# Whole-number keys and values of a cross attention made during the self attention before it, and the order of the preparation changed

## The reference, cut to the stage that changes

The program is a decoder of four layers over x of 4 x 256 x 256. The change is in layer 1: a self attention, then a cross attention over a fixed context, whose queries, keys and values are rounded to whole numbers.

## Time and profile before

| what | value |
|---|---|
| median of 3 runs | 1731.22 us (1726.04 to 1736.79) |
| the profiled execution | 1731.36 us, span 1730.0 us |
| mean granted TensorE clock | 0.856 |
| busy over the span | TensorE 1436.8, VectorE 1124.7, ScalarE 793.4, GpSimd 780.1 us |
| 540 to 560 us, in the self attention's units, busy | TensorE 20.00, VectorE 9.88, ScalarE 8.04, GpSimd 13.31 us of 20 |
| preparation of the cross attention | 596.2 to 637.0 us |
| loop of the cross attention | 637 to about 850 us |

### The profile page before, as it was taken

One profiled execution on the slowest core, in us unless ns is written; L12 is line 12 of the kernel. 1 busy time (PEld: TensorE's weight loads), 2 busy tenths in 40 slices (PEclk: granted clock), 3 DMA queues, 4 the chain that ended last, 5 costly groups with the idle time before them and its releaser, 6 DMA issues. The chain is left out here.

```text
span 1730.0 us, 25286 instructions
## 1 busy us (share of the span) xinstructions
PE 1436.8 (83%) x8043; PEld 1028.6 (59%) x8046; DVE 1124.7 (65%) x2954; ACT 793.4 (46%) x1997; POOL 780.1 (45%) x1225
## 2 busy tenths in 40 slices
PE   7999988799999939999798697165777668769999
PEld 4676654688888713333477586034555445548888
DVE  6877776265555669898555636785978579953223
ACT  3444432144343448888514314456666467742110
POOL 3888861175655547766422213265555433420000
PEclk9999997899999955555598798587888879989999
DMA  7000002000000035555420000101223156300000
GB/s 273 13 7 8 1 13 104 13 1 7 7 1 1 1 68 101 95 92 87 138 86 1 1 1 28 66 38 37 50 42 45 25 129 141 63 13 0 7 6 13
DMA packets 168835, 78.88 MB, mean 46 GB/s; under 512 B 156800, under 2 KB 161280, under 8 KB 167424
## 3 DMA queue, kind: packets, MB, share of 16 engines
q1 hardware_dynamic: 168704, 77.27, 18.9%
HBM read 38.44 MB, written 1.05 MB: 23 GB/s over the span
## 5 line engine op out<-in xcount | busy, mean ns | idle before, releaser
L101 PE MATMUL banks<-normed_t,arena_a 128*128 128x256 f32 x1120 | 259.5, 388 | 5.7 <-PEq L3434 5.7
L101 PEld LDWEIGHTS banks<-normed_t,arena_a 128*128 128x128 f32 x1120 | 217.5, 195 | 37.6 <-issue 6.8
L461 POOL TENSOR_TENSOR lut_weights<-lut_weights,arena_b 128x536 f32<-128x536 f32 x128 | 179.2, 1400 | 126.0 <-DVE arena_b L451 116.8
L594 POOL TENSOR_SCALAR work<-work,small 128x256 f32<-128x256 f32 (+1 forms) x384 | 176.6, 477 | 63.9 <-DVE small L586 63.7
L101 PE MATMUL banks<-arena_a 64*128 64x512 bf16 (+1 forms) x384 | 162.7, 543 | 30.3 <-PEq L3434 18.8
L1701 ACT ACTIVATE arena_a<-banks,work 128x1024 uint8<-128x1024 f32 x128 | 154.0, 1204 | 48.1 <-DVE work L1639 41.5
L1637 DVE TENSOR_REDUCE work<-banks 128x1 f32<-128x1024 f32 x128 | 155.4, 1214 | 25.0 <-PE banks L101 25.0
L1731 POOL TENSOR_SCALAR arena_a<-arena_a 128x1024 bf16<-128x1024 uint8 x128 | 132.3, 1045 | 65.3 <-DMA arena_a<-arena_a 63.1
L107 PE MATMUL banks<-identity,work 128*128 128x128 f32 x968 | 138.9, 286 | 24.6 <-ACT work L539 10.8
L574 ACT ACTIVATE work<-banks,small 128x256 f32<-128x256 f32 (+1 forms) x258 | 114.8, 452 | 80.6 <-DVE small L561 55.6
L107 PEld LDWEIGHTS banks<-identity,work 128*128 128x128 f32 x968 | 115.5, 147 | 47.1 <-POOL work L594 23.7
(11 more groups left out here) (449 smaller groups left out, 3193.2 us busy)
## 6 DMA issues: line engine op xcount, KB each, us to landing
arena_a<-in_L3f_wg SPq DMA_DIRECT2D x8, 512.0 KB, 3.9
arena_b<-in_lut_idx SPq DMA_DIRECT2D x8, 268.0 KB, 3.5
arena_b<-in_L_wqn SPq DMA_DIRECT2D x4, 512.0 KB, 9.6
arena_b<-in_L_wo SPq DMA_DIRECT2D x4, 512.0 KB, 12.5
arena_a<-in_L_wq SPq DMA_DIRECT2D x1, 2048.0 KB, 7.5
arena_a<-in_L_wo SPq DMA_DIRECT2D x1, 2048.0 KB, 12.4
arena_a<-arena_a SPq DMA_TRANSPOSE x128, 2.5
arena_b<-in_L2f_gv SPq DMA_DIRECT2D x1, 2048.0 KB, 8.2
```

What stands on the lines that cost most here:

```text
L101: ins = t.matmul(out, lhs_t, rhs, start=start and i == 0, stop=stop and i == n - 1)
L461: g.tensor_tensor(o, o, lut_t[j % 2], ALU.add).then_inc(*summed.up(c * LUT + j))
L594: ins = g.tensor_scalar(e[:, c], e[:, c], A.rl[n % 2][:, 2 * hh + i:2 * hh + i + 1], 0.0, ALU.mult, ALU.add)
```

```diff
@@ -1311,6 +1311,53 @@
...
+    key_cut = Cut(arena_a, 8704 + NB * CB)
+    key_scale, key_whole = [key_cut.take(64) for _ in range(NB)], [key_cut.take(512, I16) for _ in range(2)]
+    sv, rv = tiny[:, 64:66], tiny[:, 66:68]
+    value_cut = Cut(W["oc4"])
+    v16 = [value_cut.take(NB * S, I16) for _ in range(KH)]
+
+    def heads(r):
+        return r.rearrange("p (h c) -> p h c", c=HD)
+
+    def each(r):
+        return bcast(r.rearrange("p (h o) -> p h o", o=1), HD)
+
+    def whole_keys_vector():
+        for b in range(NB):
+            k_, s1, r1, ki = W["k4"][:, b * CB:(b + 1) * CB], key_scale[b][:, 0:32], key_scale[b][:, 32:64], key_whole[b % 2]
+            v.tensor_reduce(s1, heads(k_), AX.X, ALU.max, apply_absolute_value=True).then_inc(*vs.up())
+            yield None
+            v.wait_ge(*vs.now())
+            v.tensor_scalar(s1, s1, 1.0 / 127.0, 1e-8, ALU.mult, ALU.max).then_inc(*vs.up())
+            v.wait_ge(*vs.now())
+            v.reciprocal(r1, s1).then_inc(*vs.up())
+            yield None
+            v.wait_ge(*vs.now())
+            v.tensor_tensor(heads(ki), heads(k_), each(r1), ALU.mult).then_inc(*vs.up())
+            yield None
+            v.wait_ge(*vs.now())
+            v.tensor_scalar(k_, ki, 127.0, -127.0, ALU.min, ALU.max).then_inc(*vs.up())
+            yield None
+            v.wait_ge(*vs.now())
+            v.tensor_tensor(heads(k_), heads(k_), each(s1), ALU.mult).then_inc(*vs.up(L1X, "keys", b))
+            yield None
+            if b % 2:
+                k = b // 2
+                v.tensor_reduce(sv[:, k:k + 1], W["vtf"][:, k * 1024:(k + 1) * 1024], AX.X, ALU.max, apply_absolute_value=True).then_inc(*vs.up())
+                yield None
+        v.wait_ge(*vs.now())
+        v.tensor_scalar(sv, sv, 1.0 / 127.0, 1e-8, ALU.mult, ALU.max).then_inc(*vs.up())
+        v.wait_ge(*vs.now())
+        v.reciprocal(rv, sv).then_inc(*vs.up(L1X, "value_scale"))
+        yield None
+
+    def whole_values_scalar(k):
+        a.wait_ge(*(yield vs, L1X, "value_scale"))
+        a.activation(v16[k], W["vtf"][:, k * 1024:(k + 1) * 1024], ACT.Identity, scale=rv[:, k:k + 1]).then_inc(*as_.up(L1X, "rounded", k))
+
     def l1_attention():
         s = "l1a"
@@ -1391,7 +1438,7 @@
...
-            back = lut_vector(chunks)
+            back, keys = lut_vector(chunks), whole_keys_vector()
@@ -1404,6 +1451,8 @@
...
+                if n >= 4:
+                    yield from some(keys, 1)
@@ -1434,6 +1483,8 @@
...
+                if n in (33, 35):
+                    yield from whole_values_scalar((n - 33) // 2)
@@ -1476,27 +1527,20 @@
...
-        qi, ki = [ca.take(512, I16) for _ in range(2)], [ca.take(512, I16) for _ in range(2)]
-        kv, kr = [ca.take(512) for _ in range(2)], [ca.take(512) for _ in range(2)]
-        sc = [ca.take(64) for _ in range(4)]
+        kr = [ca.take(512) for _ in range(NB)]
+        cq = Cut(arena_a, key_cut.at)
+        qi = [cq.take(512, I16) for _ in range(NB)]
+        kv = [W["k4"][:, b * CB:(b + 1) * CB] for b in range(NB)]
...
+        co = Cut(W["oc4"], value_cut.at)
         oc, ot = [co.take(D) for _ in range(2)], [co.take(D) for _ in range(2)]
@@ -1538,13 +1582,17 @@
...
-            for b in range(NB):
-                if b == 1:
-                    yield from norm_tensor(s, nf, last_bank, [3], by_scalar=True)
+            def queries(b):
                 t.wait_ge(*(yield xt_a, s, b))
                 for i in range(TB):
                     ins = products(t, banks[4 + b].f[:, i * D:(i + 1) * D], with_row(xt, b, i, lambda k: W["wq4"][:, k * D:(k + 1) * D], W["bq4"]))
                 ins.then_inc(*ts.up(s, "q", b))
+
+            yield from queries(0)
+            yield from norm_tensor(s, nf, last_bank, [3], by_scalar=True)
+            yield from queries(1)
+            yield from queries(2)
+            yield from queries(3)
             for k in range(KH):
@@ -1587,31 +1635,9 @@
...
-            for b in range(NB):
+            def whole_queries(b):
                 f = HD ** -0.5
-                s1, r1 = sq[:, b * 32:(b + 1) * 32], sc[b][:, 32:64]
+                s1, r1 = sq[:, b * 32:(b + 1) * 32], key_scale[b][:, 32:64]
...
@@ -1621,13 +1647,27 @@
...
-                v.tensor_tensor(heads(qi[b % 2]), heads(banks[4 + b].f), each(r1), ALU.mult).then_inc(*vs.up(s, "q", b))
-                if b == 0:
-                    for k in range(KH):
-                        v.wait_ge(*(yield as_, s, "rounded", k))
-                        v.tensor_scalar(vq[:, k * 2048:k * 2048 + 1024], v16[k], 127.0, -127.0, ALU.min, ALU.max).then_inc(*vs.up(s, "values", k))
+                v.tensor_tensor(heads(qi[b]), heads(banks[4 + b].f), each(r1), ALU.mult).then_inc(*vs.up(s, "q", b))
+
+            def first_rest(b):
+                v.wait_ge(*(yield as_, s, "part", b, 0))
+                for i in range(TB):
+                    v.tensor_tensor(pairs(kr[b], i), pairs(kv[b], i), key_slots(b * TB + i)[:, :, :, 0, :], ALU.subtract).then_inc(*vs.up())
+                vs.all(s, "rest", b)
+
+            for i in range(NT):
+                v.memset(key_slots(i)[:, :, :, 3, :], 0.0).then_inc(*vs.up())
+            vs.all(s, "zero")
+            yield from first_rest(0)
+            yield from first_rest(1)
+            yield from whole_queries(0)
+            yield from first_rest(2)
+            yield from first_rest(3)
+            for k in range(KH):
+                v.wait_ge(*(yield as_, s, "rounded", k))
+                v.tensor_scalar(vq[:, k * 2048:k * 2048 + 1024], v16[k], 127.0, -127.0, ALU.min, ALU.max).then_inc(*vs.up(s, "values", k))
+            for b in range(1, NB):
+                yield from whole_queries(b)
             v.tensor_scalar(nsq, sq, -1.0, None, ALU.mult).then_inc(*vs.up())
             yield MEET
             for n in range(N + 14):
@@ -1659,26 +1699,24 @@
...
-            for i in range(NT):
-                a.activation(key_slots(i)[:, :, :, 3, :], id_f.rearrange("p (r e c) -> p r e c", r=H // 2, e=2)[:, :, :, 0:1].broadcast_to([P, H // 2, 2, HD]),
-                             ACT.Identity, scale=0.0).then_inc(*as_.up())
+            def part(b, n):
+                if n == 0:
+                    a.wait_ge(*(yield vs, s, "keys", b))
+                if n == 1:
+                    a.wait_ge(*(yield vs, s, "rest", b))
+                if n == 2:
+                    a.wait_ge(*(yield gs, s, "rest", b))
+                for i in range(TB):
+                    a.copy(key_slots(b * TB + i)[:, :, :, n, :], pairs(kr[b] if n else kv[b], i)).then_inc(*as_.up())
+                as_.all(s, "part", b, n)
+
             yield from norm_scalar(s, nf, None, [3], both=True)
+            a.wait_ge(*(yield loaded[4], "all"))
+            yield from part(0, 0)
+            yield from part(1, 0)
             yield from turned_scalar(s, 3, last_bank)
...
+            for b, n in ((0, 1), (2, 0), (1, 1), (3, 0), (0, 2), (2, 1), (1, 2), (3, 1), (2, 2), (3, 2)):
+                yield from part(b, n)
...
@@ -1709,21 +1747,27 @@
...
-            for b in range(NB):
-                for n in range(2):
-                    g.wait_ge(*(yield as_, s, "part", b, n))
-                    if n == 0 and b >= 2:
-                        g.wait_ge(*(yield as_, s, "split", b - 2))
-                    for i in range(TB):
-                        g.tensor_tensor(pairs(kr[b % 2], i), pairs(kr[b % 2] if n else kv[b % 2], i), key_slots(b * TB + i)[:, :, :, n, :], ALU.subtract).then_inc(*gs.up())
-                    gs.all(s, "rest", b, n)
-            for b in range(NB):
+            def second_rest(b):
+                g.wait_ge(*(yield as_, s, "part", b, 1))
+                for i in range(TB):
+                    g.tensor_tensor(pairs(kr[b], i), pairs(kr[b], i), key_slots(b * TB + i)[:, :, :, 1, :], ALU.subtract).then_inc(*gs.up())
+                gs.all(s, "rest", b)
+
+            def spread(b):
                 g.wait_ge(*(yield vs, s, "q", b))
                 for i in range(TB):
-                    g.tensor_scalar(query_slots(b * TB + i), pairs(qi[b % 2], i).rearrange("p r e (o c) -> p r e o c", o=1).broadcast_to([P, H // 2, 2, 4, HD]),
+                    g.tensor_scalar(query_slots(b * TB + i), pairs(qi[b], i).rearrange("p r e (o c) -> p r e o c", o=1).broadcast_to([P, H // 2, 2, 4, HD]),
                                     127.0, -127.0, ALU.min, ALU.max).then_inc(*gs.up())
                 gs.all(s, "spread", b)
-            yield MEET
+
+            yield from second_rest(0)
+            yield from second_rest(1)
+            yield from spread(0)
+            yield from second_rest(2)
+            yield from second_rest(3)
+            yield MEET
+            for b in range(1, NB):
+                yield from spread(b)
...
@@ -1744,16 +1788,20 @@
...
-            sp.wait_ge(*(yield as_, s, "split", NB - 1))
-            turn_keys(0)
             sp.wait_ge(*(yield gs, s, "spread", 0))
             turn_queries(0)
```

(37 more changed lines are left out.)

## The result

| | before | changed |
|---|---|---|
| median | 1731.62 us (1726.04 to 1736.79, 4 runs) | 1716.41 us (1715.87 to 1719.99, 4 runs) |
| ratio to before | | 0.9895, 95% interval 0.9865 to 0.9925 |
| profiled execution, span | 1730.0 us | 1715.5 us |

The kernel became 15.2 us faster by the medians (18.2 by the ratio); 1714.0 us had been forecast, with 1706 to 1723 as the range. The interval of the ratio holds 0.99, so whether the kernel is faster by over 1%, to which the forecast gave 0.51, or by less, to which it gave 0.46, isn't settled.

What follows compares the result with a forecast made beforehand. Bound by the preparation, its end set by a chain of ScalarE and GpSimd, then query spreads and SyncE's key turns. Sum: 1731.2 - 19.7 (preparation) + 2 (late key turns) + 0.5 (self attention) = 1714.0 us, range 1706 to 1723.

Steps and rivals of the forecast that it cites:

- Preparation: Stage between two loops, ahead of the score loop: 19.5 to 20 us less, the loop starting at about 617 instead of 637.
- Key turns behind the barrier: Score loop's start: five key turns, 6.9 us of SyncE, delay the first probability turn some 3 us; counted as 2 us.
- The three spreads of queries: On GpSimd, at the score loop's start: they fit before its first conversion; no time was charged for them.
- Self attention: Stage taking over VectorE's whole numbers (estimated 14 us for keys, about 3 us for values): priced at 0.5 us.
- The strongest way to end slower: Loop pays all 6.9 us of turns, self attention all 17 us: 1735.4 us; slower by over 1% was given 0.03.

## Why the prediction was right

**The cause.** The cross attention's preparation fell from 40.7 to 19.7 us (19.71 in a second trace of the changed kernel), and the score loop behind it grew from 208.6 to 212.1 us (211.5 in the second). Preparation and loop together are 17.6 us shorter, against 15.2 us by the medians (ratio 0.9895, interval 0.9865 to 0.9925; a second comparison gave 0.9910, 0.9879 to 0.9941).

**No part did it alone.** Each of these kernels had one part of the change or lacked one:

| kernel | preparation, us | less than the 40.7 before |
|---|---|---|
| whole numbers made during the self attention, nothing else | 37.7 | 3.0 |
| five transposes of keys by DMA (key turns) and three spreads of queries behind the barrier, nothing else | 33.7 | 7.0 |
| the same and the new order of key parts, whole numbers left in the preparation | 32.7 | 8.1 |
| the whole change, but GpSimd does both subtractions | 23.3 | 17.4 |
| the whole change | 19.7 | 21.0 |

The old order is a chain, in which ScalarE casts and GpSimd subtracts one batch after another. Freeing VectorE hardly shortens it: with VectorE's load down from 26.3 to 11.5 us those two still waited 11.4 and 11.7 us for each other. The new order needs VectorE at once, and with the whole numbers ahead of it VectorE was busy for 30.9 of 32.7 us. So moving the whole numbers was worth 3.0 us in the old order and 13.0 in the new one (32.66 less 19.70), and the new order was worth 1.1 us as long as the whole numbers stood in the preparation (33.7 less 32.7).

What the new order is worth once they are gone no run shows by itself. If the first two rows simply add up, old order, moved whole numbers and deferred tail would give 30.7 us, an estimate; the whole change takes 19.7, so the order would be worth some 11 us. Of these the sharing of the subtractions is 3.6 us, measured. Another part is an earlier start, since the zeros of the fourth key slot also left ScalarE: its first key cast comes 2.5 us after the preparation's start, and 4.7 before. The rest, about 5 us by this estimate, is put down to the skew over batches; no run had the zeros moved or the skew alone.

**The terms of the sum.**
- Preparation, forecast 19.5 to 20 us shorter by walking the new order with the old durations: 21.0. The forecast let SyncE end last, with its third key turn 19 to 20 us after the preparation's start, and VectorE before it, after 17.8. Measured, VectorE ended last, 19.2 us after the start, and SyncE's three turns were issued by about 18.4 (an estimate from their pace). The last key cast, forecast after 14.8 us, ended after 14.2. So each engine was within about 1.5 us of its forecast, but another one closed the preparation. VectorE was late because four of its subtractions took 4.00 us beside GpSimd and not 1.43.
- Key turns behind the barrier, forecast to cost the loop 2 us: 3.5 in the first pair of traces. Here a size was off. The first probability turn comes 6.6 instead of 3.9 us after the loop's start. Over all traces the loop took 211.2 us on the mean with five turns behind the barrier (five traces, 210.3 to 212.1) and 208.5 with none (three traces, 207.8 to 209.2): 2.7 us, which is that delay. Behind the first of its eight token tiles the loop took 172.4 us in every trace, so nothing was won back: the whole delay should have been charged.
- The three spreads of queries, forecast to fit before GpSimd's first conversion: they did. They end 5.9 us after the loop's start and the conversion starts after 9.2, when its transpose has landed.
- Self attention, forecast to lose 0.5 us to VectorE's added work: nothing. It took 255.83 us before and 255.84 after, with TensorE busy for 252.01 us in both. That is though the added work was heavier there than in the preparation: VectorE's busy time grew by 29.4 us (142.1 to 171.5), and only 14.8 us had left the preparation (26.3 to 11.5).
- The errors nearly cancel: 1.3 us too little off the preparation, 1.5 too little charged to the loop (in this pair), 0.5 too much to the self attention. Preparation and loop were forecast 17.2 us shorter, with the self attention's 0.5, and measured 17.6. That they are so close is luck.

**The strongest way to end slower** asked for the self attention to be delayed by VectorE's 17 us one for one and for all 6.9 us of turns to be paid in the loop. The first is refuted by 255.84 against 255.83 us, the second by a loop that is 2.7 us longer on the mean, 3.5 in the first pair, with 6.8 us of turns put ahead of it.

**What stays open.** Behind the loop the same instructions took 888.7 and 896.1 us in two traces of the changed kernel, 884.4 in one of the kernel before, 878.4 with the whole numbers moved alone. That scatter is as large as any cost that the change might have there (the mean is 6.8 us higher over the five traces with late turns than over the other three), and eight traces don't settle it. Nor is it known why loops with the same delay differ by up to 1.7 us in their first tile.

## What to carry to other kernels

Work that depends on nothing late was free beside a stage that another engine filled, even where it took twice as long there. But what such a move gives depends on what limits the stage that the work leaves. So look there first for a chain of two engines that take turns; if there is one, break it by interleaving independent batches, and then move the work. Issues put behind a barrier delay the next stage's first use of the same queue: charge the stage that delay in full if it runs at a fixed pace, as this loop did.

## What the runs showed of the hardware

VectorE's subtractions were slow beside GpSimd's work. DVE and POOL rows of the changed kernel's timeline:

```profile
598.26 1.43 DVE L1655 TENSOR_TENSOR arena_a<-work,big_b 128x256 f32<-128x256 f32 x4 [1.98 <-ACT big_b L1710]
...
600.38 2.74 POOL L1753 TENSOR_TENSOR arena_a<-arena_a,big_b 128x256 f32<-128x256 f32 x4 [3.88 <-ACT big_b L1710]
...
601.75 4.00 DVE L1655 TENSOR_TENSOR arena_a<-work,big_b 128x256 f32<-128x256 f32 x4
...
603.20 2.27 POOL L1759 TENSOR_SCALAR big_a<-arena_a 128x1024 bf16<-128x1024 int16 x2
```

Four subtractions took 1.43 us with GpSimd idle (one each 0.36 us) and the next four 4.00 us (one each 1.00 us) while GpSimd was busy: 2.6 us more, on the engine that ended last in this preparation. The Trainium skill, page "SBUF — State Buffer", section "Who interferes with whom", says that a VectorE instruction with two SBUF inputs contends with a GpSimd instruction that reads SBUF. This trace agrees, and so do the moved products of keys and scales, which also read two inputs in SBUF. Lines view, busy us and mean ns, with the whole numbers in the preparation, where GpSimd was idle but for four small operations at its start, and in the changed kernel's self attention, where GpSimd worked at the same time (one fence for each kernel):

```profile
L1345 DVE TENSOR_TENSOR work<-work,arena_a 128x512 f32<-128x512 f32 x4 | 2.8, 692 | 0.1
```

```profile
L1345 DVE TENSOR_TENSOR work<-work,arena_a 128x512 f32<-128x512 f32 x4 | 7.2, 1810 | 0.0
```

One took 0.69 us in the one place and 1.81 us in the other.

Key, query and probability turns are issued at nearly one pace, 1.36 us (10.91 us for eight key turns in a row) and 1.33 us (5.33 us for four probability turns), although by the kernel's buffers a key turn moves 128 x 1024 bf16 values and a probability turn half the bytes.

Much of the scatter between executions goes with the granted clock: over 49 executions of the kernel before, on two chips, its mean lay between 0.852 and 0.866 and the time between 1719.1 and 1744.6 us, the lower clock with the longer time (correlation -0.90). That is why the lengths of the changed stages tell more here than the totals: the same preparation came out at 19.70 and 19.71 us in two traces whose spans differ by 5.4 us.
